# Upper block triangle of the similarity, weight parts and scale columns on GpSimd, new orders

## The diff under test

The relu sums of a row block are taken from the diagonal block rightwards only. The blocks below the diagonal are the transposes of those above, so the sums missing in the rows are column sums: VectorE adds up the relu blocks over the row blocks (`acc`), and `counter` adds the sum over the partitions of `acc` with f32 products against `ones`. The f16 parts of the first hidden layer's weights move from ScalarE to GpSimd, beside those of the second hidden layer, which stay there; the flag's pass over the weights' low halves moves from VectorE to ScalarE and sums instead of taking the maximum. The scale columns move from VectorE to GpSimd, and the normalisation of groups 2 and 3 from GpSimd to ScalarE. All engines get new orders of calls.

```diff
+    COL_ADDS = NR - 2
-        act_high = [(c, loaded) for c0, c1, loaded in blocks[:2] for c in range(c0, c1, 1024)]
-        pool_high = [(c, loaded) for c0, c1, loaded in blocks[2:] for c in range(c0, c1, 512)]
+        act_high = [(c, loaded) for c0, c1, loaded in blocks[:1] for c in range(c0, c1, 1024)]
+        pool_high = [(c, loaded) for c0, c1, loaded in blocks[1:] for c in range(c0, c1, 512)]
...
 # TensorE
             def sim_half(b, i, h):
-                if n >= 2 and h == 0:
+                if n >= 2 and (h == 0 or i >= GT):
                     pe.wait_ge(relu_done, n - 1)
                 pe.wait_ge(n_lo_ready, BG * b + max(h, i // GT) + 1)
+                first = max(i * P, h * GW)
                 r = slice(b * BW + i * P, b * BW + (i + 1) * P)
-                c = slice(b * BW + h * GW, b * BW + (h + 1) * GW)
-                dst = ps_up[:, 2 * (n % 2) + h]
+                c = slice(b * BW + first, b * BW + (h + 1) * GW)
+                dst = ps_up[:, 2 * (n % 2) + h, first - h * GW:]
...
             def similarity(b, rs):
                 for i in rs:
-                    sim_half(b, i, 0)
+                    if i < GT:
+                        sim_half(b, i, 0)
                     sim_half(b, i, 1)
             def counter(g):
...
                 pe.wait_ge(relu_done, (g + 1) * GT)
+                pe.wait_ge(col_added, COL_ADDS * b + (COL_ADDS if i else GT - 1))
                 for t in range(GT):
                     j = i * GT + t
-                    mm = nc.tensor.matmul(ps_row[:, i, t * P:(t + 1) * P],
-                                          rows[:, b, j:j + 1].to_broadcast([P, P]), ident[:], start=True, stop=True)
+                    o = ps_row[:, i, t * P:(t + 1) * P]
+                    mm = nc.tensor.matmul(o, rows[:, b, j:j + 1].to_broadcast([P, P]), ident[:], start=True,
+                                          stop=(j == 0))
+                    if j:
+                        mm = nc.tensor.matmul(o, ones[:], acc[:, b, j * P:(j + 1) * P], start=False, stop=True)
             def hidden(layer, g, general, ms=range(M)):
-                if layer == 0:
-                    pe.wait_ge(w_hi_act, len(act_high))
-                    pe.wait_ge(w_his_act, len(act_high) - 1)
-                else:
-                    pe.wait_ge(w_his_pool, M)
+                pe.wait_ge(w_his_pool, (layer + 1) * M)
 # ScalarE
             def relu_sums(b, rs):
...
+                    if i >= 3:
+                        act.wait_ge(col_added, COL_ADDS * b + i - 2)
+                    elif i and b:
+                        act.wait_ge(col_added, COL_ADDS * b)
                     pair = ps_up[:, 2 * (n % 2):2 * (n % 2) + 2].rearrange("p a n -> p (a n)")
-                    nc.scalar.activation(relu_sink[:, n % 2], pair, ACT.Relu,
+                    dst = relu_sink[:, n % 2] if i else acc[:, b]
+                    nc.scalar.activation(dst[:, i * P:], pair[:, i * P:], ACT.Relu,
                                          accum_out=rows[:, b, i:i + 1]).then_inc(relu_done, 1)
+            def weights_rest(i):
+                c, w = parts[i]
...
+                nc.scalar.activation(w_lo[:, c:c + w], wf[:].bitcast(U16)[:, 2 * c:2 * (c + w):2], ACT.Copy,
+                                     accum_out=lo_most[:, i:i + 1]).then_inc(rest_done, 1)
+            def norm2(g):
+                act.wait_ge(shift2_ready, g - BG + 1)
+                for t in range(GT):
+                    ins = nc.scalar.activation(nrm[:, g, t], x1[:, g, t], ACT.Identity, bias=shift2[:, g, t:t + 1],
+                                               scale=rstd[:, 1, g, t:t + 1])
+                ins.then_inc(norm2_act, 1)
 # VectorE
+            def column_sums(b, i):
+                n = b * NR + i
+                dve.wait_ge(relu_done, n + 1)
+                if i > 1:
+                    dve.wait_ge(col_added, COL_ADDS * b + i - 1)
+                c = slice((i + 1) * P, BW)
+                nc.vector.tensor_tensor(acc[:, b, c], acc[:, b, c], relu_sink[:, n % 2, c],
+                                        ALU.add).then_inc(col_added, 1)
 # the orders, first part: VectorE
             n_rows(1)
             n_low(0)
-            columns()
             n_low(1)
             ln0(2)
             ln0(3)
+            inverse_root(2)
+            column_sums(0, 1)
             attn_weights()
-            inverse_root(2)
             inverse_root(3)
-            weights_rest(3)
-            weights_rest(0)
+            column_sums(0, 2)
+            column_sums(0, 3)
+            n_low(2)
+            column_sums(0, 4)
+            column_sums(0, 5)
+            n_low(3)
+            weights_low(0)
+            weights_low(1)
+            column_sums(0, 6)
             attn_weights_low()
...
 # GpSimd
-            row_length(0)
+            columns()
             n_rows(2)
             n_rows(3)
+            row_length(0)
+            weights_high(0)
+            weights_high(1)
             row_length(1)
-            weights_high(0)
             softplus_hi(0)
-            weights_high(1)
-            weights_high(2)
+            rstd_pow(1, 0)
             row_length(2)
             softplus_hi(1)
-            rstd_pow(1, 0)
             rstd_pow(2, 0)
             rstd_pow(1, 1)
+            rstd_pow(2, 1)
+            weights_high(2)
+            softplus_hi(2)
+            row_length(3)
             weights_high(3)
...
 # TensorE: blocks 4 to 7 of the second batch are now worked inside the branch, ahead of the first up layer
             def ffn(general):
+                similarity(1, [4])
+                similarity(1, [5])
+                counter(2)
+                similarity(1, [6])
+                similarity(1, [7])
+                attn_counter(1)
                 a_transpose(0)
                 counter(3)
```

More of the change, by code:

```diff
@@ L333, in n_rows, with shift @@
                 normalise(0, g, x[:, g], nrm[:, g], pow0[:, g, 0:GT], range(GT), n_rows_pool)
-            def norm2(g):
+            def shift(g):
+                s = step(nc.gpsimd.tensor_scalar(neg_mean[:, 2, g], mv[:, 2, g, :, 0], -1.0, 0.0,
+                                                 ALU.mult, ALU.add))
                 pool.wait_ge(rstd_ready[2], g + 1)
-                normalise(2, g, x1[:, g], nrm[:, g], rstd[:, 1, g], range(GT), norm2_pool)
+                pool.wait_ge(pool_step, s)
+                nc.gpsimd.tensor_tensor(shift2[:, g], neg_mean[:, 2, g], rstd[:, 1, g],
+                                        ALU.mult).then_inc(shift2_ready, 1)
             def norm3(g):
@@ L348, in result, with columns @@
                 nc.gpsimd.tensor_tensor(x1[:, g], x1[:, g], y2[:, g % 2], ALU.add).then_inc(out_ready, 1)
+            def columns():
+                pool.wait_ge(cols_in, 16)
+                step(nc.gpsimd.tensor_scalar(colk[:, 0:M], col[:, 0:M], 1.0 / (W_SCALE * A_SCALE), 0.0,
+                                             ALU.mult, ALU.add))
+                step(nc.gpsimd.tensor_scalar(colk[:, M:2 * M], col[:, M:2 * M], LO_SCALE / (W_SCALE * A_SCALE), 0.0,
+                                             ALU.mult, ALU.add))
+                step(nc.gpsimd.tensor_scalar(colk[:, 2 * M:4 * M], col[:, 2 * M:4 * M], 1.0 / W_SCALE, 0.0,
+                                             ALU.mult, ALU.add))
+                nc.gpsimd.tensor_scalar(colk[:, 4 * M:4 * M + 1], col[:, 4 * M:4 * M + 1],
+                                        1.0 / (N_SCALE * N_SCALE), 0.0, ALU.mult, ALU.add).then_inc(colk_ready, 1)
             def weights_high(i):
@@ L438, in weights_high @@
                                      scale=W_SCALE).then_inc(w_hi_act, 1)
-            def weights_scaled(i):
-                c, loaded = act_high[i]
+            def weights_rest(i):
+                c, w = parts[i]
+                loaded = [s for c0, c1, s in blocks if c0 <= c < c1][0]
                 act.wait_ge(loaded, 16)
-                nc.scalar.activation(w_his[:, scaled(c):scaled(c) + 1024], wf[:, c:c + 1024], ACT.Copy,
-                                     scale=W_SCALE / LO_SCALE).then_inc(w_his_act, 1)
+                nc.scalar.activation(w_lo[:, c:c + w], wf[:].bitcast(U16)[:, 2 * c:2 * (c + w):2], ACT.Copy,
[6 more added lines that the diff above has]
+                ins.then_inc(norm2_act, 1)
             def z_size(g):
@@ L513, in _ @@
             n_high(1)
+            weights_rest(0)
             weights_high(0)
             relu_sums(0, [0])
+            root(2)
             relu_sums(0, [1])
-            root(2)
+            weights_rest(1)
             root(3)
             relu_sums(0, [2])
-            attn_weights_high()
             relu_sums(0, [3])
-            weights_scaled(1)
+            weights_rest(2)
             relu_sums(0, [4])
+            weights_rest(3)
+            n_high(2)
             relu_sums(0, [5])
             z_size(0)
-            n_high(2)
             n_high(3)
+            relu_sums(0, [6])
+            relu_sums(0, [7])
```

(89 more changed lines are left out.)

121 lines of the change are left out of this document (58 added, 63 removed).

## The computation

```python
# x: (2, 1024, 128)
h = layernorm(x)
normed = h * rsqrt(max(sum(h*h), 1e-12))
sim = einsum('bnd,bmd->bnm', normed, normed)            # 1024 x 1024 in each batch, symmetric
counter = softplus(sum(relu(sim), -1) @ W1 + b1)        # 128 columns
x = x + layernorm(concat([h, counter]) @ W2)
h = layernorm(x)
h = silu((h @ w1.T) * s1) * ((h @ w2.T) * s2)           # 128 -> 512
h = gelu((h @ h1.T) * s3)                               # 512 -> 512, exact gelu
h = gelu((h @ h2.T) * s4)                               # 512 -> 512
x = x + layernorm((h @ w3.T) * s5)                      # 512 -> 128
```

## Baseline

| what | before |
|---|---|
| median of three runs | 141.31 us |
| the profiled execution: its time, its span | 141.31 us, 139.4 us |
| granted TensorE clock, mean | 0.981 of full speed |
| TensorE busy | 119.6 us (86%) |
| VectorE busy | 110.6 us (79%) |
| ScalarE busy | 107.4 us (77%) |
| GpSimd busy | 47.0 us (34%) |
| gelu_f, 128x512 from PSUM, on ScalarE | 684 ns each |
| chain of waits by engine | PE 34%, DVE 32%, ACT 17%, issue 7%, POOL 5% |

### Profiler output for the unedited kernel

How to read it: one execution, slowest core, us unless ns; L and a number is a source line. 1 busy time by engine, 2 the same in 40 slices (tenths; PEclk the granted TensorE clock), 3 DMA queues, 4 the chain that set the end, 5 groups by cost and what they waited for, 6 DMA issues and landing times.

```text
span 139.4 us, 2320 instructions
## 1 busy us (share of the span) xinstructions
PE 119.6 (86%) x722; PEld 60.6 (43%) x722; DVE 110.6 (79%) x348; ACT 107.4 (77%) x173; POOL 47.0 (34%) x72
## 2 busy tenths in 40 slices
PE   6848999889965989889999994999989999999700
PEld 2233376545624523544444443645533444465500
DVE  0989999577998889999999996698517877459790
ACT  3137999999997999997777688499999777773700
POOL 2010492097183002300337996000000034997200
PEclk9999999999999999999999999999999999999975
DMA  4899400000000000000000000000000000012202
GB/s 150 235 286 403 134 0 0 5 0 2 0 0 0 5 0 0 0 2 0 5 0 2 0 0 0 5 0 0 0 0 9 0 0 0 0 75 75 81 5 80
DMA packets 3758, 5.43 MB, mean 39 GB/s; under 512 B 416, under 2 KB 1824, under 8 KB 3744
## 3 DMA queue, kind: packets, MB, share of 16 engines
q1 hardware_dynamic: 3744, 5.25, 11.4%
HBM read 4.20 MB, written 1.05 MB: 38 GB/s over the span
## 4 chain that ended last, share of the span: by engine, by line
PE 34%; DVE 32%; ACT 17%; issue 7%; POOL 5%; DMA 2%; DVEq 0%
PE ps_two L727 9%; PE ps_two L730 9%; DVE stats L937 6%; ACT silu_f L482 4%; ACT relu_sink L425 4%; DVE he_lo L1038 4%; DVE x L1019 3%; PE ps_up L659 3%; DVE w_lo L1112 3%; PE ps_up L661 2%; PE ps_up L660 2%; POOL nrm L326 2%; DVE ho_lo L1061 2%; DVE mv L940 2%; DMA x<-data 2%
## 5 line engine op out<-in xcount | busy, mean ns | idle before, releaser
L317 POOL TENSOR_TENSOR rstd<-base,neg_half 128x4 f32<-128x4 f32 x11 | 14.1, 1280 | 48.7 <-DVE base L946 48.6
L727 PE MATMUL ps_two<-ho_hi,w_hi 128*128 128x512 f16 x64 | 24.2, 379 | 1.3 <-ACT gelu_f L506 1.2
L727 PE MATMUL ps_two<-he_hi,w_hi 128*128 128x512 f16 x64 | 24.3, 379 | 0.1
L730 PE MATMUL ps_two<-he_lo,w_his 128*128 128x512 f16 x64 | 24.3, 379 | 0.0
L730 PE MATMUL ps_two<-ho_lo,w_his 128*128 128x512 f16 x64 | 24.2, 379 | 0.0
L506 ACT ACTIVATE gelu_f<-ps_two,colk 128x512 f32<-128x512 f32 x32 | 21.9, 684 | 0.6 <-DVE sink L1038 0.6
L425 ACT ACTIVATE relu_sink<-ps_up 128x1024 f32<-128x1024 f32 x16 | 16.4, 1024 | 1.2 <-PE ps_up L661 1.1
L502 ACT ACTIVATE ho_hi<-ps_two,colk 128x512 f16<-128x512 f32 x16 | 11.0, 687 | 7.3 <-PE ps_two L730 7.3
L1038 DVE CUSTOM_DVE_ANT_0 ho_lo<-gelu_f,ho_hi 128x512 f16<-128x512 f32 x16 | 11.3, 718 | 5.2 <-ACT gelu_f L506 5.2
L502 ACT ACTIVATE he_hi<-ps_two,colk 128x512 f16<-128x512 f32 x16 | 11.0, 688 | 4.2 <-PE ps_two L730 4.1
L1061 DVE SCALAR_TENSOR_TENSOR ho_lo<-ho_hi,gate_f 128x512 f16<-128x512 f16 x16 | 10.9, 713 | 4.1 <-ACT ho_hi L491 4.1
(11 more groups left out here) (124 smaller groups left out, 261.2 us busy)
## 6 DMA issues: line engine op xcount, KB each, us to landing
wf<-h_w SPq DMA_DIRECT2D x2, 1024.0 KB, 9.6
x<-data SPq DMA_DIRECT2D x4, 256.0 KB, 3.4
wf<-up_w SPq DMA_DIRECT2D x1, 512.0 KB, 6.1
out<-x SPq DMA_DIRECT2D x2, 256.0 KB, 2.5
out<-x SPq DMA_DIRECT2D x4, 128.0 KB, 2.2
wf<-w_w SPq DMA_DIRECT2D x1, 256.0 KB, 11.8
aw<-attn_w SPq DMA_DIRECT2D x1, 128.0 KB, 4.2
ident<-identity SPq DMA_DIRECT2D x1, 64.0 KB, 3.8
```

Of the source, the lines that this page charges most:

```text
L317: nc.gpsimd.tensor_tensor(rstd[:, n - 1, g], base[:, n - 1, g], neg_half[:, 0:GT], ALU.pow).then_inc(rstd_ready[n], 1)
L727: nc.tensor.matmul(dst, w_hi[:, w], hi, start=first, stop=False)
L730: return nc.tensor.matmul(dst, w_for_lo, lo, start=False, stop=last)
```

## Timing with the edit

Run time went up by 2.7%.

| what | before | after |
|---|---|---|
| median | 141.23 us (12 runs) | 146.23 us (12 runs, 143.75 to 147.23) |
| ratio, 95% interval | | 1.0272 (1.021 to 1.0334) |
| the profiled execution: its time, its span | 141.31, 139.4 us | 145.88, 144.1 us |
| TensorE, VectorE, ScalarE, GpSimd busy | 119.6, 110.6, 107.4, 47.0 us | 118.5, 112.9, 107.1, 49.4 us |

What follows compares the result with a forecast made beforehand. Between 9 and 37 us TensorE, ScalarE and VectorE were taken as nearly full, ScalarE setting the pace; from 103 us TensorE is full. First stage 2 us and middle 1 us less: 141.3 - 2 - 1 = 138.3 us, range 135.0 to 141.8.

Steps and rivals of the forecast that it cites:

- TensorE net 5.0 us less: TensorE between 9 and 37 us: 9.1 us of products go, 4.1 us of f32 products with `ones` come back.
- ScalarE net 1.7 us less: ScalarE, first stage: 4.7 us of relu columns and four 1.05 us weight passes go; six low-half passes cost 7.2 us.
- VectorE even: VectorE, first stage: reductions (6.5 us) and columns (0.6) go, column sums of at most 8 us come.
- GpSimd's further weight passes come in idle time and the first hidden layer does not wait for them: GpSimd: four more pairs of weight passes, 1.3 us a pair, in idle time; the first hidden layer should not wait.
- The first stage shortens by about 2 us: Stretch from 9 to 37 us: only ScalarE and the mixed chain give gain, about 2 us, as VectorE is no lighter.
- About 1 us less of TensorE's wait for GpSimd's normalised rows: The chain's long middle: part of TensorE's 1.8 us wait for those rows goes, about 1 us.
- The strongest way to a slower kernel: First stage: relus wait for column sums, two or three 0.7 us waits; feed-forward starts later; 143 us; slower by over 1% 0.13.

## Afterwards

### Why the prediction was wrong

The main cause: the new orders of calls bring group 1, the second group of 512 rows, late to the feed-forward part. Its transposes start at 50.52 instead of 46.09 us and the first hidden product at 58.35 instead of 53.81; from there both kernels need the same 85.6 us. The 4.4 us at the transposes have two parts, by the profiles.

- 2.7 us come down group 1's attention chain. Its first step, counter(1), starts at 30.74 instead of 26.64 us, because TensorE's order now has it behind four row blocks of batch 1 and behind the attention products of group 0. At `rstd`, GpSimd's power step for the second normalisation of the group, the chain is at 46.33 instead of 43.61 us.
- 1.7 us are added behind that, in the up layer. norm2(1), the second normalisation of group 1, waits on VectorE behind two gates of group 0. The gates wait for the silus, and the silus stand on ScalarE behind z_size(3), the first step of a later group's softplus, which waits for counter(3). counter(3) now has eight f32 products instead of four and ran while TensorE's clock was granted at 0.51: 3.24 us, where counter(1) took 1.88. norm2(1) itself took 1.54 instead of 1.11 us.

With the steps of group 1 put in their late places in the kernel before, and nothing else, it took 146.93 us against 141.38, ratio 1.0368 (1.0282 to 1.0454); the change's own ratio is 1.0272 (1.021 to 1.0334). That a late chain is enough to make such a loss is shown. In that kernel, however, the chain was 4.9 us late at the `rstd` step (48.47 us), so the run does not measure the first part, and the second part is read from the profile and was not tried alone. Repairs of the changed kernel worked only in part. With the chain early, the up layer's old orders and batch 1's column sums left out it took 144.69 us against 141.38, ratio 1.0187 (1.0087 to 1.0286).

Point by point:

- "TensorE net 5.0 us less": in busy time 3.7 us up to 37 us, and rightly not counted as gain. The kernel before with narrower products alone took 142.29 us against 142.22, ratio 1.0004: TensorE's work there is worth nothing. The f32 products cost less than predicted: the eight of counter(1), four of them with `ones`, took 1.88 us (30.74 to 32.62), 0.235 each, where 0.29 had been assumed. At half clock, in counter(3), they took 0.4 each, which the sum did not have.
- "ScalarE net 1.7 us less": 26.1 to 25.7 us busy between 9 and 37 us, so smaller there, and again not what counted. The price of a relu column was taken from a relu of 1,024 columns and a gelu of 512; the relus themselves took 1.01 us for 1,024 and 0.28 for 128, so their busy time fell by 6.0 us over the whole kernel (16.4 to 10.4), not by 4.7.
- "VectorE even": 23.86 and 23.92 us. Right.
- "GpSimd's further weight passes come in idle time and the first hidden layer does not wait for them": right for the hidden layer. Missed was that they run beside VectorE's norm2(1), whose four instructions took 1.54 instead of 1.11 us.
- "The first stage shortens by about 2 us": this is the step that failed. Busy sums of engines were turned into a gain, with no look at what the stage ends with. It ends with two chains through counter, softplus, VectorE and GpSimd, one for each group. Group 0's did not move (up(0) at 44.63 instead of 44.37 us), and group 1's place in the new orders, which stood in the full diff, was not followed at all: the first hidden product came 4.5 us later, not 2 us earlier.
- "About 1 us less of TensorE's wait for GpSimd's normalised rows": that wait of 1.8 us went, but 1.2 us for a_hi and 0.5 us for a gate came in the same place; from the first hidden product to that of groups 2 and 3 it was 45.1 us before and 45.4 after.
- The strongest way to a slower kernel, named at 143 us, was a relu that waits for column sums. In the changed kernel those waits on ScalarE were 0.28 and 0.47 us. The later start of the feed-forward part that it also named did come, but for another reason, group 1's place in the orders. The coupling did bite only when the order was altered: with counter(1) moved forward VectorE waited 4.26 us in front of a column sum, and the kernel took 151.57 us.

The clock alone does not explain the loss; it may have a share in it, and how large a share stays open. A low clock need not cost: the kernel before with narrow products had 0.60 of full speed on average between 37 and 44 us and lost nothing. In the changed kernel the half clock falls on counter(3), which the silus now wait for; 3.24 us less 1.88 gives an estimate of 1.4 us for it. One of its twelve runs had a mean clock of 0.982 and took 143.75 us, the others 0.952 to 0.964 and 145.7 to 147.2 us, which fits, but is one run. Even this one is 2.5 us slower than the kernel before. With whole products again, which keep the clock up at counter(3), it took 146.22 us, but then counter(1) came 2.1 us later, so that run does not decide it.

### What to carry to other kernels

When a change brings new orders, follow each group's first step in them, down to the flag or bank that it waits for, before adding up busy times: here one step that came 4.1 us later headed a chain that ended 4.4 us later. Find the point behind which both kernels are equal (here the first hidden product), and look only ahead of it. Then compare the steps in between as well: where the delay shrinks and grows again (here 4.1, 2.7, 4.4 us), a second chain has joined. A new step that ties two in-order engines, as a column sum behind a relu, is safest behind everything on its engine that does not need it: here a change of order that ignored it cost VectorE a wait of 4.26 us.

### What the runs showed of the hardware

TensorE's granted clock fell to its lower level (1.2 instead of 2.4 GHz) for a time after TensorE had had waits between its products. In the kernel before with narrow products it was 0.60 of full speed on average between 37 and 44 us, with 3.6 of 7 us busy. In the changed kernel it was 0.51 from 40.8 to 44.2 us, after TensorE had been busy for 0.83 of the 3 us before 40; an f32 product with `ones` then took 0.43 us, where others took 0.22. In the first of the two the fall cost nothing, as its ratio of 1.0004 shows. That the clock follows recent activity of TensorE is what the Trainium skill says (TensorE: Matmul & The Clock Gate, section "What's actually happening"); the traces agree, 0.60 against 1.00 in the same stretch of the kernel with more products.

VectorE's norm2(1), four 128x128 tensor_scalar instructions, took 1.11 us before, with GpSimd idle for most of them, and 1.54, 2.29 and 2.79 us, in the changed kernel and two variants of it, where GpSimd had weight passes at the same time. VectorE's timeline without batch 1's column sums, then GpSimd's:

```profile
49.66 2.79 DVE L1088 TENSOR_SCALAR nrm<-x,mv,rstd 128x128 f32<-128x128 f32 x4
52.36 0.74 DVE L1111 SCALAR_TENSOR_TENSOR gate_f<-ps_up,colk,silu_f 128x512 f32<-128x512 f32 x1
```

```profile
49.66 0.62 POOL L374 TENSOR_SCALAR w_hi<-wf 128x512 f16<-128x512 f32 x1
50.35 0.62 POOL L376 TENSOR_SCALAR w_his<-wf 128x512 f16<-128x512 f32 x1
51.05 0.62 POOL L374 TENSOR_SCALAR w_hi<-wf 128x512 f16<-128x512 f32 x1
51.75 0.62 POOL L376 TENSOR_SCALAR w_his<-wf 128x512 f16<-128x512 f32 x1
```

In this stretch GpSimd keeps its 0.62 us an instruction and VectorE pays. The Trainium skill (SBUF — State Buffer, section "Who interferes with whom") says that such VectorE instructions can take a port pair shared with GpSimd, and that the one that comes second is blocked until the other is done; the trace agrees, 2.79 us for what took 1.11.
